# Second phase of a fused layer in 256-token tiles, with the down projection in high/low passes and normalization chains of 64 and 32 elements

## What was changed

The second phase now takes eight tiles of 256 tokens, 112 windows of one tile and one hidden chunk. Gate, up and h2 buffers are doubled. The down product is made in three float32r passes per 128-token block: the down weights are split into high and low parts during the first tile, the low parts are stored to DRAM and read back through a ring of three slots for each later window, and the gated product is split by a ScalarE copy and a VectorE subtraction in each window. The chain runs once for tiles 0-1 and once for tiles 2-3 with 64 elements per instruction, and once for each of tiles 4 to 7 with 32; each chain is one sequence of dependent instructions, not two alternating halves. For 15 of the 16 blocks the mixing products move to ScalarE with sums on VectorE; block 14 stays on VectorE. The order of all engines is laid out ahead of time by a small planner that assumes 4.25 us per window.

```diff
-TB = 512
-CB = TB // P
-NB = TOK // TB
+NI = NA * NJ
+MX = 2
+OWN_BLOCKS = (14,)
+RING = 3
+XS = 8
+YB = 6
...
+    lo_scr = nc.dram_tensor("down_lo_scr", (NJ, P, D), F32, kind="Internal").ap()
+    out_b = out.rearrange("(b p) d -> b p d", p=P)
...
+            UNITS = [((0, 1), 0, 0), ((2, 3), 1, 0), ((4,), 0, 0), ((5,), 0, 2), ((6,), 1, 0), ((7,), 1, 2)]
...
+            b_gate, b_up = banks[0:2], banks[2:4]
+            b_down = banks[4:6]
...
+            BEAT = 4.25
+            LAST = NI * BEAT
...
+                    def down_low(j):
+                        dve.wait_ge(dh_ready, j + 1)
+                        v.tensor_tensor(dn_lo[:, j % RING, :], dn_raw[:, j % RING, :],
+                                        dn_hi[:, j, :].bitcast(F32), ALU.subtract).then_inc(dl_ready, 1)
+
...
+                    def gate_up(i):
+                        q = i % 2
+                        dve.wait_ge(th_ready, i + 1)
+                        dve.wait_ge(up_done, i + 1)
+                        v.tensor_tensor(th[:, q, :], th[:, q, :], b_up[q][:, 0:TA], ALU.mult)\
+                            .then_inc(glu_ready, 1)
+
+                    def glu_low(i):
+                        q = i % 2
+                        dve.wait_ge(gh_ready, i + 1)
+                        if i > 1:
+                            dve.wait_ge(down_done, i - 1)
+                        v.tensor_tensor(g_lo[:, q, :], th[:, q, :], g_hi[:, q, :].bitcast(F32), ALU.subtract)\
+                            .then_inc(gl_ready, 1)
+
...
+                        for k in range(SINK):
+                            if k > 0:
+                                s.wait()
+                                s.done(v.tensor_reduce(row, by_row(p4), AX.X, ALU.add))
+                                yield
+                                s.wait()
+                                s.done(v.reciprocal(row, row))
+                                yield
+                                s.wait()
+                                s.done(v.scalar_tensor_tensor(by_row(p4), row_b(u), SCALE_UP, by_row(p4),
+                                                              ALU.mult, ALU.mult))
+                                yield
+                            s.wait()
+                            s.done(v.tensor_reduce(col_v(u), by_col(p4), AX.X, ALU.add))
+                            yield
+                            s.wait()
+                            s.done(v.reciprocal(col, col))
+                            yield
+                            s.wait()
+                            s.done(v.scalar_tensor_tensor(flat_i(p4), col_b(u), 1.0 if k == SINK - 1 else SCALE_UP,
+                                                          flat_i(p4), ALU.mult, ALU.mult))
+                            yield
+                        s.wait()
+                        v.scalar_tensor_tensor(flat_i(p4), flat_i(p4), sg[:, 2:3],
+                                               eye[:, :, 0:n, :].rearrange("p i t j -> p i (t j)"),
+                                               ALU.mult, ALU.add).then_inc(hres_ready, 1)
...
+                    def add_products(b):
+                        i = shared.index(b)
+
+                        def plan(n):
+                            k = i * 4 + n
+                            t = due["share", b] if n == 0 else due["product", b, n - 1]
+                            due["product", b, n] = scalar_slot(max(t + 1.3, adds.get(k - 2, 0) + 0.7, free[0]))
+                            free[0] = due["product", b, n] + 1.3
+
+                        while b >= MX and due.get(("store", b - MX), 1e9) + 2.4 > now[0]:
+                            yield None
+                        due["share", b] = scalar_slot(max(now[0] + 0.3, free[0]))
+                        free[0] = due["share", b] + 1.3
+                        for n in range(2):
+                            while i > 0 and i * 4 + n - 2 not in adds:
+                                yield None
+                            plan(n)
+                        for n in range(4):
+                            k = i * 4 + n
+                            while due["product", b, n] + 1.3 > now[0]:
+                                yield None
+                            if n == 0:
+                                dve.wait_ge(ini_ready, i + 1)
+                            dve.wait_ge(prod_ready, k + 1)
+                            if n > 0:
+                                dve.wait_ge(mix_added, k)
+                            v.tensor_tensor(mix[:, b % MX, :], mix[:, b % MX, :], prod[:, k % 2, :], ALU.add)\
+                                .then_inc(mix_added, 1)
+                            adds[k] = now[0]
+                            if n < 2:
+                                plan(n + 2)
+                            yield 0.6
+                        dve.wait_ge(mix_added, i * 4 + 4)
+                        yield from mix_stats(b)
+
...
+                    now, bank, free = [0.0], [0.0, 0], [0.0]
+                    wide, chains = [], []
+
+                    def advance(until):
+
+                        for entry in chains:
+                            if entry[0] <= now[0]:
+                                entry[0] = now[0] + entry[2][0]
+                                if next(entry[1], 0) == 0:
+                                    chains.remove(entry)
+                                now[0] += entry[2][1]
+                                return True
+                        for entry in list(wide):
+                            if entry[0] <= now[0]:
+                                cost = next(entry[1], 0)
+                                if cost == 0:
+                                    wide.remove(entry)
+                                if cost:
+                                    now[0] += cost
+                                    return True
+                        later = [entry[0] for entry in chains + wide if entry[0] > now[0]]
+                        now[0] = min(later + [now[0] + 0.2, until])
+                        return bool(chains or wide)
+
+                    h2_low(0)
+                    up_low(0)
+                    up_low(1)
+                    down_low(0)
+                    for w in range(NI):
+                        start, end = w * BEAT, (w + 1) * BEAT
+                        if w % NJ == 0 and w > 0:
+                            wide.insert(0, [start + 1.4, mlp_out(w // NJ - 1)])
+                        now[0] = max(now[0], start)
+                        gate_up(w)
+                        now[0] += 0.35
+                        while now[0] < start + 0.95:
+                            advance(start + 0.95)
+                        glu_low(w)
+                        now[0] += 0.35
+                        if w < NJ:
+                            if w + 1 < NJ:
+                                down_low(w + 1)
+                            if w + 2 < NJ:
+                                up_low(w + 2)
+                            if w == 3:
+                                setup()
+                            if w == 6:
+                                h2_low(1)
+                            now[0] += 1.2
+                        elif w < NI - NJ and w % NJ == 8:
+                            h2_low(w // NJ + 1)
+                            now[0] += 1.2
+                        while now[0] < end - 0.1:
+                            advance(end)
+                    wide.insert(0, [LAST + 1.4, mlp_out(NA - 1)])
+                    while advance(1e9):
...
+                    def next_down(i):
+                        s = i % RING
+                        if i < NJ:
+                            sp.wait_ge(dl_ready, i + 1)
+                            sp.dma_start(lo_scr[i], dn_lo[:, s, :].bitcast(F32)).then_inc(dl_out[s], 16)
+                        if i + RING < NI:
+                            sp.wait_ge(down_done, i + 1)
+                            if i < NJ:
+                                sp.wait_ge(dl_out[s], 16 * (i // RING + 1))
+                            load_down(i + RING)
+
...
+                    def glu_high(i):
+                        q = i % 2
+                        act.wait_ge(glu_ready, i + 1)
+                        if i > 1:
+                            act.wait_ge(down_done, i - 1)
+                        a.copy(g_hi[:, q, :], th[:, q, :]).then_inc(gh_ready, 1)
+
...
+                    def product(b, n):
+                        k = shared.index(b) * 4 + n
+                        act.wait_ge(hres_ready, UNIT[b // CA] + 1)
+                        if k >= 2:
+                            act.wait_ge(mix_added, k - 1)
+                        for ii in range(4):
+                            ins = a.activation(prod[:, k % 2, ii * P:ii * P + P], xs[:, b % XS, n * P:n * P + P],
+                                               ACT.Copy, scale=block_mixer(b, ii, n))
+                        ins.then_inc(prod_ready, 1)
+
...
```

(207 more changed lines are left out.)

1005 lines of the change are left out of this document (457 added, 548 removed).

## The program it belongs to

```python
def layer(x):                                   # _L0_attn_ref
    h = rmsnorm(x, ln1_w); h = x + mamba2(h, ...)          # first phase
    h2 = rmsnorm(h, ln2_w)
    mlp = silu(h2 @ gate_w.T) * (h2 @ up_w.T) @ down_w.T   # 1792 hidden features
    return h + mlp

def streams(x):                                 # _L0_ffn_ref, 4 streams of 128 features
    x_norm = x * rsqrt(mean(x * x) + eps)
    H_res  = sinkhorn_log(x_norm @ W_res.T + base)         # 4x4 per token, 50 iterations, tau 0.1
    H_pre  = softmax(x_norm @ W_pre.T + base);  H_post = softmax(x_norm @ W_post.T + base)
    H_res  = (1 - g) * I + g * H_res
    y = einsum(x_streams, H_pre) @ W_branch
    return einsum(H_res, x_streams) + einsum(y, H_post)

x = x + layernorm(layer(layernorm(x)))
x = x + layernorm(streams(layernorm(x)))
```

## Where the time went without the edit

| | before |
|---|---|
| median of 3 runs | 1018.82 us (1018.28 to 1019.17) |
| profiled execution: its own time / its span | 1015.19 us / 1013.4 us |
| TensorE busy / VectorE / ScalarE / GpSimd | 824.5 / 780.8 / 296.1 / 196.9 us |
| first and last down product start | 343.7 us, 880.7 us |
| mean granted TensorE clock | 0.916 |

### Its profile

One profiled execution on the slowest core, in us unless ns is written; L12 is line 12 of the kernel. 1 busy time (PEld: TensorE's weight loads), 2 busy tenths in 40 slices (PEclk: granted clock), 3 DMA queues, 4 the chain that ended last, 5 costly groups with the idle time before them and its releaser, 6 DMA issues.

```text
span 1013.4 us, 13951 instructions
## 1 busy us (share of the span) xinstructions
PE 824.5 (81%) x3840; PEld 607.3 (60%) x3840; DVE 780.8 (77%) x3733; ACT 296.1 (29%) x694; POOL 196.9 (19%) x287
## 2 busy tenths in 40 slices
PE   5799999999974999999999889999889999641000
PEld 4678777878852666667666556666557666331000
DVE  6898798888785311116799984999985999949998
ACT  5555565655564311111121022120112110112004
POOL 2212222321220000003000353000480002440006
PEclk9899999999997899999999999999999999855555
DMA  8101001100112910002000022000030000110001
GB/s 334 43 1 63 37 27 62 62 4 37 42 45 80 376 44 0 1 1 84 1 1 2 1 84 83 0 1 1 0 125 0 0 1 1 42 41 1 0 1 41
DMA packets 19464, 44.79 MB, mean 44 GB/s; under 512 B 2256, under 2 KB 9040, under 8 KB 18768
## 3 DMA queue, kind: packets, MB, share of 16 engines
q1 hardware_dynamic: 19408, 44.21, 12.0%
HBM read 31.62 MB, written 12.58 MB: 44 GB/s over the span
## 4 chain that ended last, share of the span: by engine, by line
DVE 29%; issue 21%; PE 11%; POOL 6%; ACT 1%; POOLq 0%; DVEq 0%; ACTq 0%
PE bank L1816 6%; DVE mix L1722 4%; DVE colv L1674 4%; DVE colv L1675 4%; DVE rowv L1669 3%; DVE pm L1670 3%; DVE rowv L1668 3%; DVE pm L1676 3%; PE bank L1846 3%; PE bank L1875 2%; POOL mix L1366 2%; POOL x L1299 1%; DVE glu L1555 1%; PE bank L1863 1%; DVE mix L1701 1%
## 5 line engine op out<-in xcount | busy, mean ns | idle before, releaser
L1846 PE MATMUL bank<-down_sb,glu 128*128 128x512 f32 x448 | 200.8, 592 | 0.0
L1846 PEld LDWEIGHTS bank<-down_sb,glu 128*128 128x128 f32 x448 | 83.9, 190 | 85.4 <-issue 82.4
L1415 ACT ACTIVATE th<-bank 128x512 f32<-128x512 f32 x56 | 33.5, 597 | 337.9 <-PE bank L1816 296.2
L1555 DVE TENSOR_TENSOR glu<-th,bank 128x512 f32<-128x512 f32 x56 | 38.3, 684 | 119.1 <-PE bank L1816 98.4
L1816 PE MATMUL bank<-h_hi,gate_hi 128*128 128x512 f32 x224 | 108.6, 485 | 5.9 <-DVE h_lo L1522 5.3
L1816 PE MATMUL bank<-h_hi,up_hi 128*128 128x512 f32 x224 | 91.9, 410 | 13.8 <-DVE glu L1555 13.8
L997 PE MATMUL bank<-u_hi,win_hi 128*128 128x256 f32 x320 | 97.9, 306 | 4.5 <-ACT dt_h L480 3.1
L997 PE MATMUL bank<-u_lo,win_hi 128*128 128x256 f32 x320 | 90.5, 283 | 0.0
L997 PE MATMUL bank<-u_hi,win_lo 128*128 128x256 f32 x320 | 90.4, 283 | 0.0
L1816 PE MATMUL bank<-h_lo,up_hi 128*128 128x512 f32 x224 | 89.4, 399 | 0.0
L1816 PE MATMUL bank<-h_hi,up_lo 128*128 128x512 f32 x224 | 89.4, 399 | 0.0
(11 more groups left out here) (213 smaller groups left out, 1694.8 us busy)
## 6 DMA issues: line engine op xcount, KB each, us to landing
x_t<-in_x SPq DMA_DIRECT2D x8, 512.0 KB, 4.3
h_scr<-h SPq DMA_DIRECT2D x8, 512.0 KB, 2.6
h2t_scr<-h2t SPq DMA_DIRECT2D x8, 512.0 KB, 2.8
h_raw<-h2t_scr SPq DMA_DIRECT2D x8, 512.0 KB, 6.1
hm<-h_scr SPq DMA_DIRECT2D x8, 512.0 KB, 4.2
x<-in_x SPq DMA_DIRECT2D x16, 256.0 KB, 3.3
out<-mix SPq DMA_DIRECT2D x16, 256.0 KB, 2.0
gate_raw<-in_gate_w SPq DMA_DIRECT2D x1, 3584.0 KB, 17.1
```

The costliest lines, as they stand in the source:

```text
L1415: a.activation(th[:, :], b_gate[:, :], ACT.Silu).then_inc(th_ready, 1)
L1555: v.tensor_tensor(glu[:, j % 2, :], th[:, :], b_up[:, :], ALU.mult)\
L1846: ins = t_.matmul(b_down[t][:, :], glu[:, j % 2, t * P:t * P + P], down_sb[:, j, :], start=(j == 0), stop=(j == NJ - 1))
```

## A guess before measuring

The prediction took TensorE to pace the second phase until about 881 us, then VectorE's dependent chain alone. 1018.8 - 29 (TensorE) - 22 (tail) = 968 us, 8 in 10 between 938 and 1003.

## On the chip

The edit saved 1.7% of the run time.

| | before | after |
|---|---|---|
| median | 1018.55 us (4 runs, 1018.17 to 1019.17) | 1001.29 us (4 runs, 999.7 to 1002.9) |
| profiled execution: its own time / its span | 1015.19 / 1013.4 us | 1002.9 / 1001.2 us |
| end of the last down product | 881.3 us | 857.2 us |
| from there to the end of the last vector instruction | 130 us | 141.5 us |
| VectorE busy from 340 us on | 509.2 us | 496.0 us |

Ratio 0.983, 95% interval 0.9813 to 0.9847: faster by 17 us, 1.7%. The forecast was 968 us; the time lies 2 us inside its range of 938 to 1003 us, with a third of the change that was forecast. The two profiled executions differ by 12 us and not by 17, since executions of one kernel differ by a few us.

A forecast was written before the change was run, and what follows sets the result against it.

The forecast's parts named there:

- 4.25 us per window: TensorE in the second phase: gate and up 2.83 us plus down 1.42 us per window, 476 us for 112 windows.
- TensorE's part: Second phase paced by TensorE: about 508 us where it took 537, so -29 us.
- the tail: Time from the last down product, paced by VectorE's chain: 108 us in all where it took 130, so -22 us.
- 25 us of small stream products: TensorE's small stream products, said to stay: about 25 us by estimate from the stream records.
- 7 us of stalls: TensorE's stalls in the second phase: 7 us allowed, fewer than before since the banks are doubled.
- VectorE would keep up, "tightly": VectorE beside TensorE: expected to keep up despite the added splits, tightly in tiles 4 to 7, where chains overlap.
- their preparation and mixing: Tail outside the chain: two blocks instead of four prepared and mixed, falling from 57 us to about 35.
- a chain of 73: Last chain in the tail: 300 dependent steps at about 0.24 us, no gain from alternation, again some 73 us.
- three quarters of the mixing arithmetic: VectorE's mixing: three quarters of its arithmetic leaves VectorE, counted as relief against the added splits; no time given.
- half as many chain instructions: VectorE's chains for tiles 0 to 3: half as many instructions issued, counted as relief; no time given.

## Afterwards

### Why the forecast direction was right and its size wrong

The change took 17 us off where 51 were forecast (968 us; measured 1001.3). The direction was right because TensorE's part became shorter; the other part, the tail, moved against the forecast. The tail is the time from the end of the last down product to the last vector instruction; the chain is the 50 dependent row and column normalizations that VectorE does for each tile.

**TensorE's part was sized nearly right.** It was to take 508 us, from 4.25 us per window, 25 us of small stream products and 7 us of stalls. An undisturbed window took 4.26 us, and from the first down product to the end of the last it took 857.2 - 339.5 = 517.7 us; it had taken 537.6. Of the 41 us above 112 windows, TensorE's waits are about 14, twice the stalls that were allowed, and about 27 are left for the stream products:

```profile
PE bank L2063 <- ACT xpt L1918: 3.9, 5, 2.1
PE bank L2001 <- DVE up_lo L1309: 3.5, 1, 3.5
PE bank L2059 <- DVE ybr L1581: 2.6, 2, 1.5
PE bank L2052 <- ACT tr L1901: 2.5, 2, 1.8
PE bank L2033 <- DVE g_lo L1353: 1.4, 2, 1.0
PE bank L2042 <- DVE xs L1414: 0.3, 1, 0.3
```

These are TensorE's waits from 340 to 857 us (total, times, longest). The new down passes wait 1.4 us in all for the new VectorE split. TensorE's part was to be 29 us shorter than before and was 20 us shorter; since the first down product also came 4 us earlier, it ended 24 us earlier.

**The step that failed is the tail.** The forecast said that VectorE would keep up, "tightly", so that only two 128-token blocks instead of four remain after the last down product, and took 35 us for their preparation and mixing plus a chain of 73: 108 us. The tail took 141.5 us, 12 more than before the change. What remained was not two blocks but eight: the mixing of tiles 4 to 7, the last 48 us of tile 5's chain, all of tile 6's but its first 12 us and all of tile 7's.

**That this left-over work is the cause is shown by taking it away.** With the chains of tiles 0 to 6 shortened to 5 of 50 iterations, tile 7's whole and the order planned again, so that the earlier tiles' mixing moves ahead of the tail, the last down product ended at 857.6 us against 857.2, the tail fell to 106.6 us and the time to 968.7 us. The 108 us were right for a tile that has VectorE to itself (its chain 69.7 us where 73 were forecast, the rest 37 where 35 were); the difference, 141.5 - 106.6 = 35 us, is what the left-over streams of tiles 4 to 6 cost, where the forecast missed by 33. Its parts: 33.2 - 18.8 = 14 us in preparing tile 7, 90.2 - 69.7 = 20.5 us in its chain. The last mixing took 18 us in both. With only the chain steps of tiles 4 to 6 removed and their mixing left in the same places, the tail was still 132.1 us, so 9 of the 35 us go with those chain steps. The other 25 go with the rest of those tiles' streams, though this split rests on two runs of which only the second had its order planned anew. Against the run with the short chains the tail has 24 more product sums, 6 more statistics and 5 more final adds, 16.3 + 4.1 + 3.8 = 24 us of VectorE. The sizes agree; that each of these us lengthens the tail by one is not shown.

How the left-over work stands in the last chain's way, VectorE's timeline when only tile 7's chain is open (start, length, instruction):

```profile
954.11 0.19 DVE L1534 SCALAR_TENSOR_TENSOR pm<-rowv,pm 128x32 f32<-128x32 f32 x1
954.22 0.68 DVE L1657 TENSOR_TENSOR mix<-mix,prod 128x512 f32<-128x512 f32 x1
954.82 0.20 DVE L1538 TENSOR_REDUCE colv<-pm 128x8 f32<-128x32 f32 x1
```

A sum of an earlier tile's products stands in the queue between two chain steps. It takes 0.60 us from its start to the next, and the steps are 0.71 us apart where they are 0.23 without it. While tile 7 is still being prepared, at 857 to 890 us, the same sums and the steps of two open chains stand between its instructions.

**Why VectorE did not keep up.** The forecast counted "three quarters of the mixing arithmetic" and "half as many chain instructions" as relief. In the trace's busy time from 340 us on the relief is 13 us (509.2 us before, 496.0 after). VectorE also had less time beside TensorE with chains open, and used it less well. The stretches from the first chain's start to the last down product and from there to the end (length, then busy time of TensorE's matmuls, its weight loads, VectorE, ScalarE, GpSimd), before:

```profile
490.40:881.30 390.90, 371.90 (x1371) 251.15 (x1369) 358.47 (x2177) 62.32 (x136) 77.74 (x97) 0.98 0.06 21
881.30:1013.40 132.10, 15.37 (x60) 12.70 (x60) 113.91 (x721) 24.77 (x66) 32.30 (x47) 0.51 0.06 20
```

and after:

```profile
490.00:857.20 367.20, 356.42 (x2497) 331.45 (x2495) 310.07 (x1540) 142.63 (x398) 34.06 (x87) 0.99 0.27 81
857.20:1001.20 144.00, 8.95 (x33) 6.59 (x32) 123.76 (x798) 50.75 (x153) 18.04 (x43) 0.52 0.04 15
```

With chains open beside TensorE, VectorE was busy 358 of 391 us before, 92%, and 310 of 367 us after, 84%. That is 48 us less work done there. Ahead of the first chain it did 25 us more than before, so that, with the 13 us less in all, 10 us more came to lie in the tail, 124 us for 114, and the tail grew by 12. Of the 57 us that VectorE was idle beside TensorE after the change, 24 went in waiting for the up product of the window and 11 for stream logits from TensorE. Whether another order would give them back is not shown.

In the busy times of the lines, the mixing fell from 80 us to 46 (41 of them sums of ScalarE's products), and the chain's six lines from 370 us to 334. Against that stand 46 us for the low part of the gated product, 9 more for gate times up in halves, 9 for the low part of the down weights, and 12 us for each of two residual adds that GpSimd did (the second but for the last tile's), the first of which replaces a normalization of 15. Busy times of lines overlap, so they do not add up to VectorE's busy time.

**A 64-element step is no relief.** VectorE's timeline in the chain of tiles 0-1, after the change:

```profile
521.74 0.22 DVE L1528 TENSOR_REDUCE rowv<-pm 128x16 f32<-128x64 f32 x1
...
522.84 0.25 DVE L1541 RECIPROCAL colv<-colv 128x16 f32<-128x16 f32 x1
```

and two halves that alternate, before the change:

```profile
912.77 0.32 DVE L1674 TENSOR_REDUCE colv<-pm 128x8 f32<-128x32 f32 x2
...
914.16 0.32 DVE L1674 TENSOR_REDUCE colv<-pm 128x8 f32<-128x32 f32 x2
```

Four steps of the 64-element chain take 1.10 us, 0.275 each. The two halves take 1.39 us for six steps, 0.23 each for the same 64 elements. The 64-element chain has half the instructions, but each one waits for the one before it. Besides, a chain for two tiles cannot start until the second is through: VectorE had 34 us of work in the 90 us ahead of 490 us. (The kernel before, with its tiles of 512 tokens, started its first chain at 490 us too.) With one 32-element chain for every tile instead, the first chain started at 429 us and the kernel took 993.9 us, 6 to 7 less. The run does not tell apart what the earlier start and what the shorter step gave. The Trainium skill's page "VectorE: DVE Perf Modes", section "Rules for kernel authors", says of chained operations: "Minimize op *count*, not sems". Here half the count went with the longer step, and twice the count with the shorter time: for dependent chains that can alternate, these runs do not bear the rule out.

**What was not it.** The order was planned for windows of 4.25 us and they took 4.62. Planned for 4.6, the kernel took 1000.9 us: the tail fell by 8 us and TensorE's part grew by 6. And VectorE's total load does not set the time one for one: with the low part of the gated product made once and not in each window, VectorE's busy time fell by 25 us and the time by 6 to 8, to 992.9. Whether the tail could be shortened without leaving work out, by spacing the mixing otherwise, was not tried.

### What to carry to other kernels

When an engine runs behind the bottleneck, a tail is what it has not finished, not what the last tile needs: before sizing the tail by one tile, compare a tile's whole path on that engine, beside everything else there, with the interval at which tiles arrive (here the chain alone took 106 to 153 us against 65, and parts of four tiles were left). A shorter bottleneck stage leaves less time for the work beside it. A chain of dependent small instructions is sized by its step interval, not by its instruction count: here two independent chains that alternate took as long per iteration as one (1.39 us), three 1.70 us, and a wide instruction of 0.60 us in the queue between two steps of a lone chain made the step 0.48 us longer.

### What the runs showed of the hardware that was not expected

How long a step of the normalization chain takes depends on how many chains alternate. One 32-element chain alone, late in the tail after the change:

```profile
973.67 0.19 DVE L1528 TENSOR_REDUCE rowv<-pm 128x8 f32<-128x32 f32 x1
973.89 0.20 DVE L1531 RECIPROCAL rowv<-rowv 128x8 f32<-128x8 f32 x1
...
975.06 0.19 DVE L1528 TENSOR_REDUCE rowv<-pm 128x8 f32<-128x32 f32 x1
```

Three alternating, at 891 us:

```profile
891.48 0.36 DVE L1528 TENSOR_REDUCE rowv<-pm 128x8 f32<-128x32 f32 x3
...
893.18 0.36 DVE L1528 TENSOR_REDUCE rowv<-pm 128x8 f32<-128x32 f32 x3
```

An iteration of six steps takes 1.39 us alone and 1.70 us for three chains: 0.23 us per instruction where each waits for the last, 0.094 where two others stand between. Two chains also take 1.39 us, 0.116 per instruction. The page "VectorE: DVE Perf Modes" of the Trainium skill, section "The DRAIN you can't avoid", says that an operation that is not held can start before the one ahead of it has ended, and that a semaphore after each operation costs nothing extra. The trace agrees with the first: instructions of 0.18 to 0.20 us follow each other 0.094 us apart. The second was measured on eight copies. Here each instruction of all three chains signals a semaphore and waits for one, and that leaves them 0.094 us apart; but where the wait is for the result of the instruction just ahead, it is 0.23.
